# Preparing weights earlier among the V tiles, V ahead of two band tiles, and last-stage transposes by DMA

## The diff under test

Items of weight preparation get a table of their own (FIRST): three for some of tiles 3 to 13 (the first of three is done ahead of the tile's other vector work), one or two for others, none for tile 14. The ternary items go to CH alone and use BL for a mask only. The first pair's band tiles 0 and 1 no longer wait for the last stores of prepared weights, and V of pair 0 is loaded behind band tiles 0 and 1, ahead of 2 and 3. The halved chunks are 6, 8, 10 and 12 in place of 8, 10, 12 and 14. The splits of the projection slices move from steps 6 and 22 to 9 and 25; two parts of the context normalisation fall in one step. In the last stage each tile is transposed by two DMAs on the SyncE queue (the high and the low half, 256 KB each) from AC straight into QB: TensorE's transposes, their PSUM buffers and the copies by ScalarE and VectorE are gone. The second norm of tile 15 comes behind the result of tile 13, where it stood ahead of it. Removed and added semaphores, and first-stage transposes whose arguments alone change, are left out.

```diff
@@ -155,7 +155,7 @@
 
 
 def halved_chunk(c):
-    return c in (8, 10, 12, 14)
+    return c in (6, 8, 10, 12)
 
 
 def halved(s):
@@ -343,11 +340,23 @@
 
 
 
+    FIRST = (0, 3, 6, 8, 11, 14, 16, 18, 19, 21, 22, 24)
+
     def items(t):
-        return range(2 * t - 6, 2 * t - 4) if 3 <= t < 15 else ()
+        return range(FIRST[t - 3], FIRST[t - 2]) if 3 <= t < 14 else range(0)
+
+
+    def early(t):
+        return items(t)[:1] if len(items(t)) == 3 else range(0)
+
+    def late(t):
+        return items(t)[len(early(t)):]
 
     def stage(n):
         return CH if n % 2 == 0 else BL
+
+    def ternary(n):
+        return CH[:, n % 2 * 1024:n % 2 * 1024 + 1024]
 
 
     def sync_program(e):
@@ -425,15 +434,17 @@
                                 [[BROW - 1, 32], [1, 32]])).then_inc(c_b[slot], 16)
 
 
-        e.wait_ge(g_w[1], 16 * 8)
+        e.wait_ge(v_pr, 24)
         e.wait_ge(s_z, 2)
         e.wait_ge(g_p, 32)
-        for m in range(4):
-            load_band(0, m)
+        load_band(0, 0)
+        load_band(0, 1)
         e.wait_ge(p_v, 16)
         e.wait_ge(g_v[0], 128)
         e.wait_ge(g_v[1], 128)
         load_v(0)
+        load_band(0, 2)
+        load_band(0, 3)
         load_v(1)
         for s in range(NSTEP):
             p, ls = s // 32, s % 32
@@ -460,7 +471,8 @@
             if p == NPAIR - 1 and 1 <= ls <= 24:
                 if ls == 1:
                     e.wait_ge(p_f, u_k(p, 3) + 1)
-                    e.wait_ge(g_w[0], 16 * 8)
+                    for k in range(2):
+                        e.wait_ge(g_w[k], 16 * 8)
                 o = (ls - 1) * 1024
                 e.dma_start(out=X[:, o:o + 1024], in_=wp_d[:, o:o + 1024]).then_inc(c_wp, 16)
 
@@ -493,13 +505,26 @@
         for b in range(2):
             e.wait_ge(p_sc[b], NSTEP)
         load_ctx(1)
-        for t in range(2, NT + 3):
+
+        def transposed(t, part):
+            o = t % 2 * 2048 + part * 1024
+            e.dma_start_transpose(QB[:, o:o + 1024].rearrange("p (a b) -> p a b", a=8),
+                                  ACB[:, o:o + 1024]).then_inc(c_t2[t % 2], 16)
+
+        for t in range(NT + 1):
+            if t >= 2:
+                e.wait_ge(v_o, t - 1)
+                store_out(t - 2, 0, D)
             if t < NT:
-                e.wait_ge(v_x1, t - 1)
-                load_again(t)
-            if t >= 4:
-                e.wait_ge(v_o, t - 3)
-                store_out(t - 4, 0, D)
+                e.wait_ge(a_hi2, t + 1)
+                if t >= 2:
+                    e.wait_ge(p_ff, t - 1)
+                transposed(t, 0)
+                e.wait_ge(v_lo2, t + 1)
+                transposed(t, 1)
+            if t + 2 < NT:
+                e.wait_ge(v_x1, t + 1)
+                load_again(t + 2)
             if t in (4, 8):
                 e.wait_ge(p_wo, t)
                 e.wait_ge(g_c[1], 32 * 8)
@@ -799,8 +824,7 @@
             mm.then_inc(p_wo, 1)
 
         def ffn_tile(t):
-            e.wait_ge(a_tc2, t + 1)
-            e.wait_ge(v_tc2, t + 1)
+            e.wait_ge(c_t2[t % 2], 32 * (t // 2 + 1))
             if t == 0:
                 e.wait_ge(v_f, u_s(15, 1) + 1)
             elif t < NT - 1:
@@ -826,15 +850,9 @@
         row_sum(15, 0)
         row_sum(15, 1)
         wo_tile(1)
-        e.wait_ge(a_ev, 32)
         for t in range(NT):
-            if t < NT - 1:
-                transposes(t, v_lo2, a_tc2, v_tc2, p_t2, AVB, t)
             if t + 2 < NT:
                 wo_tile(t + 2)
-            if t == NT - 2:
-                e.wait_ge(v_x1, NT - 1)
-                transposes(NT - 1, v_lo2, a_tc2, v_tc2, p_t2, AVB2, 0)
             ffn_tile(t)
 
 
@@ -1049,11 +1067,12 @@
 
                 e.wait_ge(g_w[n % 2], 16 * ((n - 8) // 2))
                 if n == 16:
+                    e.wait_ge(g_w[1], 16 * 4)
                     e.wait_ge(v_fs, 3)
-                e.tensor_scalar(out[:, 1024:2048], ws, cc(NTHR), None,
-                                ALU.is_lt).then_inc(v_fg, 1)
+                below = BL[:, n % 2 * 1024:n % 2 * 1024 + 1024]
+                e.tensor_scalar(below, ws, cc(NTHR), None, ALU.is_lt).then_inc(v_fg, 1)
                 e.wait_ge(v_fg, n - 15)
-                e.scalar_tensor_tensor(out[:, 0:1024], ws, cc(THR), out[:, 1024:2048],
+                e.scalar_tensor_tensor(ternary(n), ws, cc(THR), below,
                                        ALU.is_gt, ALU.subtract).then_inc(v_pr, 1)
 
 
@@ -1067,6 +1086,8 @@
             e.tensor_scalar(cc(NTHR), cc(SSB), -0.5, None, ALU.mult).then_inc(v_fs, 1)
 
         for t in range(2, NT):
+            for n in early(t):
+                prepare(n)
             if t + 1 < NT:
                 copy_low(t + 1)
             if t + 2 < NT:
@@ -1081,7 +1102,7 @@
                 if t == 8:
                     thresholds()
                 low_band(0, t // 4 - 1)
-            for n in items(t):
+            for n in late(t):
                 prepare(n)
 
         def sum_out(hf, b):
@@ -1162,12 +1183,14 @@
                     low_band(0, 3)
                 if ls in (5, 9, 13, 17):
                     low_band(p + 1, ls // 4 - 1)
-                if ls == 6:
+                if ls == 9:
                     split_wk(p + 1)
-                if ls == 22 and p < NPAIR - 2:
+                if ls == 25 and p < NPAIR - 2:
                     split_wq(p + 2)
-            if hf >= 0 and s % 16 in (1, 2, 4, 5, 6):
-                normalize_context(hf, (1, 2, 4, 5, 6).index(s % 16))
+            if hf >= 0 and s % 16 in (1, 2, 4, 5):
+                normalize_context(hf, (1, 2, 4, 5).index(s % 16))
+                if s % 16 == 5:
+                    normalize_context(hf, 4)
 
         def x1_at(t):
             return TB[:, X1O + t % 3 * 1024:X1O + t % 3 * 1024 + 1024]
@@ -1186,10 +1209,10 @@
             e.wait_ge(v_x1, t + 1)
             if t >= 1:
                 e.wait_ge(v_lo2, t)
-            if t >= 2:
-                e.wait_ge(p_t2, t - 1)
             statistics(x1, t, v_ln2, 9 * t)
             normalize(x1, xn, t, v_ln2, a_sd2, 9 * t)
+            if t >= 2:
+                e.wait_ge(c_t2[t % 2], 32 * (t // 2))
             low_tile(xn, t, a_hi2, v_lo2)
 
         def result(t, c0, c1):
@@ -1202,10 +1225,7 @@
                                    x1_at(t)[:, c0:c1], ALU.mult, ALU.add).then_inc(v_o, 1)
 
         for t in range(NT):
-            if t < NT - 1:
-                second_norm(t)
-            if t == NT - 2:
-                second_norm(NT - 1)
+            second_norm(t)
 
             if t == 0:
                 sum_out(15, 0)
@@ -1214,10 +1234,6 @@
                 normalize_context(15, t)
             if t == 3:
                 normalize_context(15, 4)
-            e.wait_ge(p_t2, t + 1)
-            o = t % 2 * 2048 + 1024
-            bank = AVB2 if t == NT - 1 else AVB
-            e.tensor_copy(out=QB[:, o:o + 1024], in_=bank[:, 1024:2048]).then_inc(v_tc2, 1)
             if t >= 1:
                 result(t - 1, 0, D)
         result(NT - 1, 0, 512)
@@ -1298,22 +1314,27 @@
             high_wv(dc)
         first_norm(3)
         copy_high(2)
+        def high_wo(n):
+            if 8 <= n < 16:
+                e.wait_ge(c_ws[n % 2], 16 * (n // 2 + 1))
+                if n >= 10:
+
+                    e.wait_ge(g_w[n % 2], 16 * ((n - 8) // 2))
+                e.activation(out=stage(n)[:, 0:1024],
+                             in_=WS[:, n % 2 * 1024:n % 2 * 1024 + 1024],
+                             func=AF.Identity).then_inc(a_wo, 1)
+
         for t in range(2, NT):
+            for n in early(t):
+                high_wo(n)
             if t + 1 < NT:
                 copy_high(t + 1)
             if t + 2 < NT:
                 first_norm(t + 2)
             if t % 4 == 0:
                 high_band(0, t // 4 - 1)
-            for n in items(t):
-                if 8 <= n < 16:
-                    e.wait_ge(c_ws[n % 2], 16 * (n // 2 + 1))
-                    if n >= 10:
-
-                        e.wait_ge(g_w[n % 2], 16 * ((n - 8) // 2))
-                    e.activation(out=stage(n)[:, 0:1024],
-                                 in_=WS[:, n % 2 * 1024:n % 2 * 1024 + 1024],
-                                 func=AF.Identity).then_inc(a_wo, 1)
+            for n in late(t):
+                high_wo(n)
         e.wait_ge(c_const, 64)
 
         def clip(s, b):
@@ -1364,22 +1385,13 @@
             deviation(t, v_ln2, a_sd2, 9 * t)
             if t == 0:
                 e.wait_ge(p_f, u_s(15, 1) + 1)
+
             if t >= 2:
-                e.wait_ge(p_t2, t - 1)
+                e.wait_ge(c_t2[t % 2], 32 * (t // 2))
             high_tile(TB[:, XN2O:XN2O + 1024], t, v_ln2, a_hi2, 9 * t)
 
         for t in range(NT):
-            if t < NT - 1:
-                second_norm(t)
-            if t == NT - 2:
-                second_norm(NT - 1)
-            e.wait_ge(p_t2, t + 1)
-            if t >= 2:
-                e.wait_ge(p_ff, t - 1)
-            o = t % 2 * 2048
```

(29 more changed lines are left out.)

## The program it belongs to

```python
def _layernorm(x, eps=1e-5): return (x - mean(x)) / sqrt(var(x) + eps)

def attn(x, Wa, ba, rel_emb, sn_bias, Wo, bo):
    q, k, v = split_heads(x @ Wa.T + ba)
    scores = q @ k.T
    rp = clip(pos[None, :] - pos[:, None], -16, 16) + 16
    scores = (scores + einsum('bhqd,qkd->bhqk', q, rel_emb[rp])) / sqrt(64)
    t = relu(scores + sn_bias); t = t * t
    return merge_heads((t / (t.sum(-1) + 1e-8)) @ v) @ Wo.T + bo

def ffn(x, W):
    scale = max(mean(abs(W)), 1e-5)
    return x @ (clip(round(W / scale), -1, 1) * scale).T

x = x + attn(_layernorm(x), Wa, ba, rel_emb, sn_bias, Wo, bo)
x = x + ffn(_layernorm(x), L0_ffn_weight)
```

## Where the time went without the edit

| quantity | before |
|---|---|
| time, median of 3 executions | 1767.62 us |
| lowest execution | 1767.21 us |
| time of the profiled execution | 1771.07 us |
| its span, slowest core | 1769.5 us |
| spans of the 8 cores | 1755.5 to 1769.5 us |
| PE busy (share of the span) | 1690.3 us (96%) |
| VectorE (DVE) busy | 1369.3 us (77%) |
| ScalarE (ACT) busy | 1138.0 us (64%) |
| PE share of the chain that ended last | 76% |
| one bl part of a band tile, issue to landing | 2.3 us (32 KB) |
| one x tile for the last stage, issue to landing | 4.2 us (512 KB) |
| one V load, median of 8, issue to landing | 6.3 us (1024 KB) |

### Profiler output for the unedited kernel

The page is one execution under the profiler, slowest core; times in us unless marked ns, Lnnn a source line. Parts: engine busy times, 40 slices in busy tenths (PEclk is TensorE's granted clock), DMA queues, the critical chain, the costliest instruction groups (busy, mean ns, idle before and its releaser), DMA issues.

```text
span 1769.5 us, 33706 instructions; the slowest of 8 cores (1755.5 to 1769.5 us)
## 1 busy us (share of the span) xinstructions
PE 1690.3 (96%) x11392; PEld 720.3 (41%) x11558; DVE 1369.3 (77%) x1486; ACT 1138.0 (64%) x1192; POOL 127.7 (7%) x138
## 2 busy tenths in 40 slices
PE   6998986999999999999999999999999998999998
PEld 3444442334434433443443344344333233444444
DVE  7666854798989889898988989988898885554544
ACT  3122125888888888888888888888988991111111
POOL 1011101100110010011001001000100000000000
PEclk9999998999999999999999999999999999999999
DMA  7367444111411321231141123113112423133211
GB/s 229 118 184 219 160 146 127 59 47 30 127 49 39 86 79 49 54 100 49 42 109 52 53 62 89 57 36 98 72 32 52 131 66 130 48 130 98 60 60 48
DMA packets 183703, 153.67 MB, mean 87 GB/s; under 512 B 114864, under 2 KB 155952, under 8 KB 183536
## 3 DMA queue, kind: packets, MB, share of 16 engines
q1 hardware_dynamic: 167328, 94.06, 21.2%
q0 software_dynamic: 15488, 56.76, 8.7%
q10 hardware_dynamic: 720, 0.69, 0.1%
HBM read 86.28 MB, written 65.14 MB: 86 GB/s over the span
## 4 chain that ended last, share of the span: by engine, by line
PE 76%; DVE 7%; issue 6%; SPq 4%; DMA 3%; ACT 2%; POOL 0%; DVEq 0%; ACTq 0%; POOLq 0%
PE sc L605 16%; PE av L670 16%; PE fp L556 15%; PE sc L795 9%; PE fp L818 6%; PE sc L533 5%; PE av L659 3%; DVE ac L1113 3%; SPq L414 2%; PE fp L578 2%; SPq L422 2%; DMA wprep<-bl 2%; PE sc L631 1%; PE av L525 1%; ACT tb L1326 1%
## 5 line engine op out<-in xcount | busy, mean ns | idle before, releaser
L1326 ACT ACTIVATE tb<-sc,cst 128x1024 f32<-128x1024 f32 x502 | 532.9, 1112 | 184.2 <-PE sc L605 124.9
L1113 DVE TENSOR_TENSOR ac<-ac,tb 128x1024 f32<-128x1024 f32 x480 | 575.9, 1238 | 68.0 <-ACT tb L1335 66.3
L1335 ACT ACTIVATE tb<-tb 128x1024 f32<-128x1024 f32 x512 | 512.6, 1054 | 5.9
L670 PE MATMUL av<-tb,vb 128*64 128x512 f32 x1600 | 376.1, 602 | 12.1 <-DMA vb<-vdram 11.3
L605 PE MATMUL sc<-qb,kb 64*128 64x512 bf16 (+8 forms) x3792 | 380.6, 337 | 5.0 <-ACT tb L1326 4.8
L556 PE MATMUL fp<-xnt,wh 128*128 128x512 bf16 x1421 | 326.1, 379 | 13.2 <-issue 7.8
L605 PEld LDWEIGHTS sc<-qb,kb 64*128 64x128 bf16 x3792 | 153.8, 94 | 271.2 <-issue 161.4
L556 PEld LDWEIGHTS fp<-xnt,wh 128*128 128x128 bf16 x1536 | 141.2, 97 | 176.9 <-issue 21.8
L670 PEld LDWEIGHTS av<-tb,vb 128*64 128x64 f32 x1600 | 106.8, 137 | 190.5 <-issue 177.6
L1101 DVE TENSOR_TENSOR tl<-tb 128x1024 bf16<-128x1024 f32 x112 | 147.0, 1313 | 38.7 <-ACT tb L1335 38.7
L795 PE MATMUL sc<-xnt,kb 128*128 128x512 bf16 x752 | 168.1, 381 | 5.8 <-DMA kb<-ctxlo 4.9
(11 more groups left out here) (119 smaller groups left out, 1227.9 us busy)
## 6 DMA issues: line engine op xcount, KB each, us to landing
banddram<-pt POOLq DMA_DIRECT2D x32, 1024.0 KB, 4.8
bl<-banddram SPq DMA_DIRECT2D x576, 32.0 KB, 2.3
cl<-banddram SPq DMA_DIRECT2D x576, 2.0 KB, 1.8
tb<-x SPq DMA_DIRECT2D x16, 512.0 KB, 5.6
ws<-wat SPq DMA_DIRECT2D x16, 512.0 KB, 7.5
ws<-wft SPq DMA_DIRECT2D x16, 512.0 KB, 6.8
vb<-vdram SPq DMA_DIRECT2D x8, 1024.0 KB, 6.3
ws<-x SPq DMA_DIRECT2D x16, 512.0 KB, 4.2
```

What stands on the lines that cost most here:

```text
L670: mm = e.matmul(AV[hh * 64:hh * 64 + 64, b * 512:b * 512 + 512], VB[:, vo:vo + 64], TB[:, to:to + 512], start=(c == 0), stop=(c == 15), ti ...
L1113: e.tensor_tensor(acc, acc, tt, ALU.add).then_inc(v_add, 1)
L1326: e.activation(out=TB[:, to:to + 1024], in_=SC[b][:, 0:1024], func=AF.Relu, bias=cc(SNB), scale=1.0).then_inc(a_re[b], 1)
L1335: e.activation(out=TB[:, to:to + 1024], in_=TB[:, to:to + 1024], func=AF.Square).then_inc(a_t, 1)
```

## A guess before measuring

TensorE, busy 96% of the span and heading the chain of waits, was taken to bound the kernel. The terms summed as 1767.6 - 11 - 4 - 15 + 4 = 1741.6 us, predicted as 1742 us, range 1727 to 1762.

## Measured

The kernel now needs 0.73% less time.

The changed kernel takes 1755.16 us (median), against 1767.55 us for the kernel before in the same comparison: ratio 0.9927, 95% interval 0.9907 to 0.9946, 12.4 us less. The kernel before was timed again beside each group of runs, so two runs are also compared by their ratios to it (0.001 is 1.8 us); where the two ways differ, both are given.

What follows compares the result with a forecast made beforehand.

Steps and rivals of the forecast that it cites:

- Evening out the weight items: V tiles: evening out weight items returns part of the idle TensorE time not spent waiting for V, -4 us.
- the placement ahead: V tiles: the new table puts three items in front of some tiles, a drawback counted within the -4 us.
- V behind two band tiles: Start of head pairs: V issued some 15 us earlier, so TensorE's 11.3 us wait nearly vanishes, -11 us.
- DMA transposes: Last stage: 16 tiles' transposes leave TensorE, -15 us; the DMAs that replace them are hidden, except for tile 15.
- tile 15: End of last stage: second norm starts behind FFN 13's result, last FFN near 1761 instead of 1759, +4 us with margin.
- The middle stage: Middle stage: four halved chunks stay four and the moved splits lie off TensorE's path, 0 us.
- The rival, DMA transposes too slow for the tile's 17 us: Last stage: 12 us per 256 KB transpose, over 100 us longer, end near 1845 us; slower by over 2% given 0.07.

## Afterwards

### Why the forecast had the sign and the range, and missed the V tiles

The forecast was 1742 us, 26 us less than before; measured were 1755.2 us, 12.4 us less, inside the range of 1727 to 1762. The main cause of the measured outcome: about 25 us of real gains in the other three stretches, of which the new item table took 11.5 us back in the V tiles. With the even table put back alone the kernel took 1742.9 us.

- **The step that failed: "Evening out the weight items can return part of the rest, but it also puts three items in front of some tiles: -4 us".** Measured +11.5 us (last V product at 252.9 us in place of 241.4, mean of 8 cores). The table of before was the even one, two items for each of 12 tiles; the new one made it uneven, and it was not costed through its buffers. Items 0 to 7 are sums and store nothing; 8 to 15 split Wo and 16 to 23 make the ternary FFN weight, and these store. Items alternate between two load buffers and two staging buffers, so an item needs the store of the item two before it. With three storing items in one tile the third needs the first one's store, and GpSimd issues that behind the tile's V store: item 8 was done at 114.1 us, its store issued at 125.9, and item 10 went on at 132.8 us. VectorE stood for 6.7 us at item 8 (waiting for its load) and 8.0 us at item 10. A second late store, that of the last Wo item behind a band store in tile 8, held the first ternary item for 6.6 us. TensorE waited in all 19.2 us on the slowest core for what VectorE delivered late; on average over the cores it was 15.3 us, against 7.6 before and 6.7 with the even table. With three items only in tiles 3 and 4, whose items store nothing, and two in each of the others, the last V product started at 239.1 us and the kernel took 1741.2 us, 14.0 less than as changed. With the table kept and no item ahead, it started at 260.7 us: the placement ahead, which I had noted as a risk, softens the crowding.
- **V behind two band tiles, forecast -11 us.** The stretch became 9.2 us shorter, and TensorE's wait for V, 11.3 us on the slowest core and 9.3 on average, is gone, so the size was near. The split between the two causes had not been made: with V behind four band tiles again (and the even table) the stretch was 2.6 us longer than with the even table alone. The freed start of the band loads did the other 6.4 us.
- **DMA transposes, forecast -15 us for TensorE's share and +4 us for tile 15.** Net -11 against -8.9 measured, and with the old last stage put back the stage was 9.3 us longer. A tile got 0.89 us shorter (18.16 to 17.27 us), 11.6 us over the 13 distances from FFN 0 to FFN 13, and the start of the stage 0.7 us. From FFN 13's start to the end the kernel got 3.5 us longer, though the transposes of two tiles, 1.8 us, fell away there: tile 15 cost about 5 us, the forecast had 4. The last FFN starts only 1.1 us later; but behind 5.9 us without work it took 8.84 us on the slowest core, where the one ahead took 7.07, at a granted clock of 0.77 (9.4 us on average). The forecast had no term for that.
- **The middle stage, forecast 0.** Measured -7.1 us. This step failed too. It had the four halved chunks as worth the same wherever they stand, as TensorE's work per halved chunk does not change, and left out what stands on VectorE just ahead of TensorE's wait for it. The halved chunk at 14 made the last adds late for the row sums: TensorE waited for them 8.4 us before, 3.7 us in the changed kernel (core 4), and 12.8 us with the chunks alone put back (there the moved splits or the merged normalisation, which the forecast had at nothing too, come on top), which made the stretch 9.2 us longer and the kernel 5.4 us slower (7 by the ratios). So 4.7 of the 7.1 us are this. Another part looks like the clock's, though no run isolates it: before, TensorE came out of the 11.3 us wait for V at a granted clock of 0.68 (276 to 282 us), and its first 16 context products took 5.30 us where the next two groups of 16 took 3.65. The stretch from first context product to first row sum is 71.0 us before and 68.2 after (means of 8 cores). Against both, the wait for the context's last load ahead of the first Wo product grew from 4.2 to 6.0 us; why is open.
- **The rival, DMA transposes too slow for the tile's 17 us.** It did not come: a transpose of 256 KB landed 3.2 us after its issue (3.1 to 3.8, 32 of them) and kept the queue for 1.27 us.

So the forecast came near by the size of two of its terms, and the range held partly by luck: the V tiles missed by 15.5 us one way and the middle stage by 7.1 the other, and without the second the kernel would have ended at the range's upper edge.

### What to carry to other kernels

When background work is packed more densely into a stage, follow its buffers first: an item's store sits in some engine's queue behind that tile's own work, and as soon as two users of one buffer fall into one tile, the in-order engine that serves the critical path waits in between. The same comes when the tile has another long store, as the band store here. Two per tile with two buffers, or dense tiles only for items that store nothing, kept TensorE's waits for VectorE at 6.7 and 6.3 us, against 15.3; the dense tiles gained nothing over the even ones. And with TensorE 96% busy, look for the few places where it waits for another engine (here the row sums): moving work away from just before such a place took 4.7 us of waits off it, without a change to TensorE's own work, and with that one move put back the kernel took 5.4 us longer.

### What the runs showed of the hardware

**The clock after a pause.** Two pauses show what they cost beyond themselves. Around the wait for V in the kernel before, 11.3 us long, the granted clock was 0.53 (262 to 276 us) and then 0.68 (276 to 282 us); for the last FFN of the changed kernel, behind 5.9 us without work, it was 0.77 (1742.4 to 1751.2 us), against 1.00 in the one ahead (1729.4 to 1736.4 us). These are means over stretches at the levels of 1.2 and 2.4 GHz. In the last stage it made 31 products take 8.84 us in place of 7.07, so the pause of 5.9 us cost 1.8 us more; on the other cores the last FFN took up to 9.9 us. The Trainium skill, page "TensorE: Matmul & The Clock Gate", Part 1, says that "the default state is throttled, and activity releases the throttle"; these rows agree.

**The DMA transpose.** A 128x1024 bf16 transpose from SBUF to SBUF landed in 3.2 us, and the page of the changed kernel counts 33,792 more packets of under 512 B than that of the kernel before (148,656 against 114,864): 1,056 for each of the 32 transposes. A plain store of 256 KB on the same queue landed in 2.0 us. The Trainium skill, page "Advanced Engine Details and Errata", section "X-Bar Transpose (TRN2)", says that transpose DMAs are as fast as regular ones; for one transfer of this size the trace shows 3.2 against 2.0 us, though the store goes to DRAM and the transpose to SBUF, so it is a comparison of landing times only, and no run shows the two in bulk.
